# Self products moved between adjacency products, and unread products placed in TensorE's waits

**Profile.** The page is one execution under the profiler, slowest core; times in us unless marked ns, Lnnn a source line. Parts: engine busy times, 40 slices in busy tenths (PEclk is TensorE's granted clock), DMA queues, the critical chain, the costliest instruction groups (busy, mean ns, idle before and its releaser), DMA issues.

```text
span 1718.0 us, 30050 instructions
## 1 busy us (share of the span) xinstructions
PE 1442.1 (84%) x8781; PEld 915.8 (53%) x8781; DVE 1110.5 (65%) x3298; ACT 574.7 (33%) x956; POOL 940.5 (55%) x1273
## 2 busy tenths in 40 slices
PE   5999999977899889979598899929888888888874
PEld 3555555556444375567576687615544444444443
DVE  5999999943633545445422470549888788788776
ACT  1444444421211110110101091215555555555550
POOL 0322222477766777776774000067777777777770
PEclk9999999989899989969577898969999999999997
DMA  4211111110111340120000000064333333333330
GB/s 108 65 60 60 59 59 59 55 21 2 36 47 54 87 110 21 42 56 3 4 2 2 0 2 22 5 81 106 90 88 85 90 87 85 89 88 85 89 99 14
DMA packets 122384, 95.12 MB, mean 55 GB/s; under 512 B 54262, under 2 KB 110355, under 8 KB 122195
## 3 DMA queue, kind: packets, MB, share of 16 engines
q1 hardware_dynamic: 93058, 69.58, 14.3%
q0 software_dynamic: 27648, 24.55, 7.2%
q10 hardware_dynamic: 1608, 0.06, 0.1%
HBM read 72.98 MB, written 21.13 MB: 55 GB/s over the span
## 4 chain that ended last, share of the span: by engine, by line
PE 46%; POOL 22%; DVE 14%; issue 10%; ACT 3%; DMA 3%; POOLq 1%; ACTq 0%; DVEq 0%
POOL adj L602 22%; PE ps L1533 19%; PE ps L1585 6%; DVE H L701 5%; PE ps L1428 3%; PE ps L1627 2%; PE ps L1434 2%; PE ps L1711 2%; PE ps L1559 2%; PE ps L1457 2%; PE ps L1641 2%; PE ps L1731 2%; DVE H L702 2%; ACT adj L1344 2%; PE ps L1675 1%
## 5 line engine op out<-in xcount | busy, mean ns | idle before, releaser
L1731 PE MATMUL ps<-adj 128*128 128x392 f16 x2496 | 436.1, 332 | 85.0 <-DVE adj L1133 85.0
L579 POOL DMA_INDIRECT zst<-in_node_type,zix x416 | 417.7, 1004 | 157.9 <-issue 131.5
L602 POOL DMA_INDIRECT adj<-hv_nodes,H x416 | 409.0, 983 | 129.8 <-issue 125.9
L1731 PEld LDWEIGHTS ps<-adj 128*128 128x128 f16 x2496 | 237.5, 98 | 255.4 <-DVE adj L1133 87.1
L1533 PE MATMUL ps<-adj,H 128*96 128x384 f16 (+3 forms) x1800 | 323.6, 343 | 48.4 <-ACT H L1281 48.4
L1533 PEld LDWEIGHTS ps<-adj,H 128*96 128x96 f16 (+1 forms) x1800 | 207.7, 117 | 158.7 <-issue 60.2
L701 DVE TENSOR_SCALAR H<-dinv_q,big 128x400 f16<-128x400 f16 x784 | 199.6, 314 | 26.6 <-PE ps L1428 26.6
L1428 PE MATMUL ps<-H 128*128 128x400 f16 x784 | 162.6, 339 | 21.2 <-DVE H L702 19.7
L548 POOL COPY big<-big 128x12 f32 x196 | 31.7, 201 | 222.9 <-DVE H L702 184.3
L1428 PEld LDWEIGHTS ps<-H 128*128 128x128 f16 x784 | 81.2, 116 | 105.7 <-issue 60.7
L1224 ACT ACTIVATE adj<-ps 128x400 f32 (+1 forms) x196 | 98.7, 504 | 112.5 <-PE ps L1428 108.8
(11 more groups left out here) (310 smaller groups left out, 1947.4 us busy)
## 6 DMA issues: line engine op xcount, KB each, us to landing
adj<-type_src_rows SPq DMA_DIRECT2D x104, 119.0 KB
adj<-gate_edges SPq DMA_DIRECT2D x104, 96.0 KB
S<-in_edge_attr SPq DMA_DIRECT2D x104, 80.0 KB
zst<-in_node_type,zix POOLq DMA_INDIRECT x416
adj<-hv_nodes,H POOLq DMA_INDIRECT x416
gate_edges<-big SPq DMA_DIRECT2D x26, 192.0 KB
gate_edges<-S SPq DMA_DIRECT2D x26, 192.0 KB, 2.0
relu<-big SPq DMA_DIRECT2D x6, 648.0 KB
```

The costliest lines, as they stand in the source:

```text
L579: g.indirect_dma_start(out=zst[:, j % 2, k:k + 1], out_offset=None, in_=d["node_type"][:, None], in_offset=bass.IndirectOffsetOnAxis(ap=zi ...
L602: g.indirect_dma_start(out=lh[:, b % LB, k, :], out_offset=None, in_=HV_d, in_offset=bass.IndirectOffsetOnAxis(ap=ldst[:, c:c + 1], axis=0 ...
L1731: ins = mm(ps[:, 2 * g_ + c, 0:SH], mst[:, par, k, 2 * FW * g_:2 * FW * (g_ + 1), :].rearrange("p m a -> p (m a)"), ohn[:, par, k, c * SH: ...
```

**Old kernel.**

| | before |
|---|---|
| median of 3 runs | 1717.19 us (1716.57 to 1724.53) |
| the profiled execution: its own time, its span | 1719.73 us, 1718.0 us |
| TensorE busy | 1442.1 us (84%) |
| VectorE busy | 1110.5 us (65%) |
| GpSimd busy | 940.5 us (55%) |
| ScalarE busy | 574.7 us (33%) |
| chain that ended last | TensorE 46%, GpSimd 22%, VectorE 14%, issue 10% |
| mean granted clock of TensorE | 0.922 |

**Task.**

```python
# L0: four graph convolutions, 48 -> 144 -> 432 -> 144 -> 48 features
h = relu(batchnorm(gcn_conv(x, W_in, ...)))             # convolution 0
h = batchnorm(relu(gcn_conv(h, Wc1, ...) + te1))        # convolution 1
h = batchnorm(relu(gcn_conv(h, Wc2, ...) + te2))        # convolution 2
x = x + relu(batchnorm(gcn_conv(h, W_out, ...)))        # convolution 3
# L1: two layers (4 and 5), each with a self product beside the neighbours
def _sage_mean(x, ...):
    agg = segment_sum(x[src], dst)
    h_neigh = agg / maximum(deg, 1.0)[:, None]
    return x @ W_self + h_neigh @ W_neigh + b
# L2: two weighted sums over neighbours (6 and 7)
# L3: a gate for each edge, summed into its source node, then a layer norm
```

**Patch.** A function `keep_awake(n, bank)` issues n matmuls of 128 x 128 by 512 columns from `adj` into a PSUM bank that nobody reads before it is written again. It is called with 4 to 66 of them at places where TensorE waits for other engines, and with one for each node tile of the second fold. `self_product` no longer runs as a block behind the first quarter: `spmm` calls it before each node tile's two products, where it does transposes of group j before tile 4 + 3j and the products of group j before tile 6 + 3j.

```diff
@@ -1514,10 +1514,16 @@
                 with pe.Fori(0, NT - 1) as t:
                     degrees(t)
                 degrees(NT - 1, NC - P * (NT - 1)).then_inc(s["all_deg"], 1)
+            def keep_awake(n, bank=0):
+
+                for _ in range(n):
+                    mm(ps[:, bank, :], adj[:, 0, P:2 * P], adj[:, 0, 512:1024], start=True, stop=True)
+
             pe.wait_ge(s["adj_i"], 1)
             pe.wait_ge(s["g_evac"], NPAIR + 2)
-
-            def spmm(i, q, gi, hview, midway=None):
+            keep_awake(12)
+
+            def spmm(i, q, gi, hview, midway=None, between=None):
 
                 u = UNIT0[i] + (2 * q + gi if GROUPS[i] == 2 else q)
                 m0, m1 = (P * gi, P * gi + P) if GROUPS[i] == 2 else (0, C2P)
@@ -1529,6 +1535,8 @@
                         pe.wait_ge(s["h_ready"], NPART * i + t // 5 + 1)
                     if t == 10 and midway is not None:
                         midway()
+                    if between is not None:
+                        between(t)
                     for c in range(2):
                         ins = mm(ps[0:m1 - m0, bank + c, 0:hw], hview[:, t, :, :, :].rearrange("p g h f -> p (g h f)")[:, m0:m1],
                                  adj[:, t, QCOL[q] + c * hw:QCOL[q] + (c + 1) * hw], start=(t == 0), stop=(t == NT - 1))
@@ -1606,9 +1614,12 @@
                     spmm(i, q, 1, H3)
                     if q % 2 == 0:
                         third_group(i, q // 2)
+                pe.wait_ge(s["spmm_evac"], UNIT0[i] + 7)
+                keep_awake(8, 2 * (UNIT0[i] % 2))
                 feature_blocks(i, 3, rows, m, wv)
 
             def folded(i, rows, m, F):
+                keep_awake(22 if i == 1 else 16)
                 pe.wait_ge(s["fold_t"], i)
                 pe.wait_ge(*((s["w2_in"], 16) if i == 1 else (s["w3_in"], 64)))
                 pe.wait_ge(s["fe_evac"], FE0[i] + 8 * m)
@@ -1619,6 +1630,8 @@
                 for t in range(NT):
                     k = NT * (i - 1) + t
                     p = t // 2
+                    if i == 2:
+                        keep_awake(1)
                     pe.wait_ge(s[f"ring{p % 4}"], 16 * ((i - 1) * len(range(p % 4, NPR, 4)) + p // 4 + 1))
                     if t >= 4:
                         pe.wait_ge(s["cv_evac"], k - 3)
@@ -1627,8 +1640,10 @@
                         ins = mm(ps[:, 4 + t % 4, 0:F], lhs, wreg[0:rows, mi * F:(mi + 1) * F], start=(mi == 0), stop=(mi == m - 1))
                     ins.then_inc(s["cv_done"], 1)
 
+            keep_awake(54)
             feature_conv(1, R2, M2, wreg[:, :].rearrange("p (g f) -> p g f", g=3))
             folded(1, R2, M2, C3)
+            keep_awake(14)
             feature_conv(2, R3, M3, wreg[:, 720:1152].rearrange("p (g f) -> p g f", g=3))
             folded(2, R3, M3, C)
 
@@ -1641,43 +1656,40 @@
                     ins = mm(ps[:, 4 + q % 2, width * j:width * j + width], S[0:rows, q % 2, P * j:P * j + P], wv, start=True, stop=True)
                 ins.then_inc(s["nq_done"], 1)
 
-            def node_conv(i, wv, meanwhile=None):
+            def node_conv(i, wv, between=None):
                 for q in range(4):
-                    spmm(i, q, 0, H1, (lambda: node_tiles(i, q - 1, wv)) if q else None)
-                    if q == 0 and meanwhile is not None:
-                        meanwhile()
+                    spmm(i, q, 0, H1, (lambda: node_tiles(i, q - 1, wv)) if q else None, between if q == 0 else None)
                 node_tiles(i, 3, wv)
 
+            keep_awake(7)
             node_conv(3, comb[0:C2P, :])
+            keep_awake(4)
             bn_sums(1, hY, Hf1, C, s["nq_evac"], 4)
 
-            def self_product(layer, wv):
-
-                if layer == 0:
-                    pe.wait_ge(s["w1_ready"], 5)
-                idf = wreg[:, 288:416]
-
-                def transposes(j):
-                    k = 7 * layer + j
+            def self_product(layer, t):
+
+                wv = wreg[0:C, 3 * C * layer:3 * C * layer + C]
+                j, part = (t - 4) // 3, (t - 4) % 3
+                k = 7 * layer + j
+                if part == 0 and 0 <= j < 7:
+                    if k == 0:
+                        pe.wait_ge(s["w1_ready"], 5)
                     if k >= 2:
                         pe.wait_ge(s["self_evac"], k - 1)
-                    for t in range(4 * j, min(4 * j + 4, NT)):
-                        ins = nc.tensor.transpose(ps[0:C, 4 + k % 2, P * (t % 4):P * (t % 4) + P], hA[:, t, :], idf)
+                    for x in range(4 * j, min(4 * j + 4, NT)):
+                        ins = nc.tensor.transpose(ps[0:C, 4 + k % 2, P * (x % 4):P * (x % 4) + P], hA[:, x, :], wreg[:, 288:416])
                     ins.then_inc(s["tr_done"], 1)
-
-                transposes(0)
-                for j in range(7):
-                    k = 7 * layer + j
-                    if j < 6:
-                        transposes(j + 1)
+                if part == 2 and 0 <= j < 7:
                     pe.wait_ge(s["tr_evac"], k + 1)
-                    for t in range(min(4, NT - 4 * j)):
-                        ins = mm(ps[:, 6 + k % 2, C * t:C * t + C], turned(k)[:, t * P:t * P + P], wv, start=True, stop=True)
+                    for x in range(min(4, NT - 4 * j)):
+                        ins = mm(ps[:, 6 + k % 2, C * x:C * x + C], turned(k)[:, x * P:x * P + P], wv, start=True, stop=True)
                     ins.then_inc(s["self_done"], 1)
 
+            keep_awake(66)
             pe.wait_ge(s["adj_noi"], 1)
-            node_conv(4, wreg[0:C2P, C:2 * C], lambda: self_product(0, wreg[0:C, 0:C]))
-            node_conv(5, wreg[0:C2P, 4 * C:5 * C], lambda: self_product(1, wreg[0:C, 3 * C:4 * C]))
+            node_conv(4, wreg[0:C2P, C:2 * C], lambda t: self_product(0, t))
+            keep_awake(11)
+            node_conv(5, wreg[0:C2P, 4 * C:5 * C], lambda t: self_product(1, t))
 
             pe.wait_ge(s["nq_evac"], 12)
             id16 = ident16
@@ -1719,6 +1731,7 @@
             for k in range(4):
                 ins = nc.tensor.transpose(ps[0:NB, 7, P * k:P * k + P], zf[:, :, k], wreg[:, 288:416])
             ins.then_inc(s["z_turned"], 1)
+            keep_awake(8)
             node_conv(7, comb[0:C2P, :])
 
             def scatter(b, par, first=False, last=False):
```

**Forecast.** TensorE was taken to bound 365 to 1125 us, at half clock where the change acts. Self products 26, fold 5, ramps 12 and batch-norm sums 3, less 3 for overruns, gave 43 us saved: 1674 us, range 1660 to 1689.

**Outcome.** Faster: a run takes 1.7% less time than it did.

The changed kernel takes 1691.79 us, the median of 4 runs (1689.49 to 1694.12), against 1719.61 us of the kernel before, measured beside it: 27.8 us less, a ratio of 0.9831 with a 95% interval from 0.9814 to 0.9848. 1674 us was predicted, with a range from 1660 to 1689.

What follows compares the result with a forecast made beforehand.

Steps and rivals of the forecast that it cites:

- That time saved on TensorE between 365 and 1125 us reaches the end: 365 to 1125 us: TensorE bounds it, VectorE, ScalarE and GpSimd follow, so time saved there should shorten the whole kernel.
- Self products, 26 us: First quarters of layers 4 and 5: full clock between wide adjacency products, 22 against 35 to 36 us, 26 saved together.
- Second fold, 5 us saved: Second fold: 22.66 us at half clock become 11.3, 25 unread products add 5.5, so 5 us saved.
- The strongest way to the slower side: Unread products fail to restore the clock: layer 4's 66 overrun by 12 us, fold's 25 add 11; near 1730 us; slower 0.03.
- Batch-norm sums, 3 us: Batch-norm sums: a gain of 3 us in the forecast's sum.
- Ramps, 12 us: Slow starts after waits: 2.7 us saved twice at feature layers, 1 to 2 us at other filled waits, 12 us together.
- The 3 us taken off for unread products that outlast their wait: Filled waits, such as the 66 products ahead of layer 4: some fills outlast their wait, costing 3 us in all.

**Why the prediction was partly right and its time wrong.**

The kernel gained 27.8 us of the 43 that were forecast, and 1691.8 us lies outside the range of 1660 to 1689. The main cause of the gain is the clock of TensorE in the self products of layers 4 and 5: moved between wide adjacency products they run at a granted clock of 1.00, where before the two first quarters had 0.65 and 0.67. With this move alone, and no unread product, the kernel took 1701.0 us against 1718.8; with the unread products alone it took 1707.1. The main cause of the miss is the second fold, where one unread product per node tile was to hold the clock at full and did not.

- **That time saved on TensorE between 365 and 1125 us reaches the end** held. The stages saved 29.3 us and the span fell by 29.3 us; what stands behind layer 5 took 736.3 us before and 735.7 after.
- **Self products, 26 us.** The mechanism was right, the sum beneath it was not: 22.3 us were saved over the two layers in the traces (67.0 to 55.8 us and 63.3 to 52.2). The forecast set 22 us against the 35 to 36 us of a first quarter before. But that stretch also holds the first 20 adjacency products of the second quarter, which the 22 us lack, and the seventh group has one node tile and not four. The chains of layer 4, before and after, show the 20 products (after, with the last two of the first quarter):

```profile
880.80 6.27 PE ps L1533 x20
887.07 1.27 PE ps L1641 x12
```

```profile
865.63 3.71 PE ps L1541 x22
869.33 1.27 PE ps L1656 x12
```

At the full clock the 20 are 3.3 us, and the three missing tiles of the last group take off 1.3 (three quarters of 1.72): 24 us for the same stretch, where 24.3 and 23.8 were measured. Layer 4 waits 1.2 us for the weights that VectorE prepares, layer 5 1.0 us for the first copy. Nearly all of it is the clock and not hidden waiting: with the self products left as a block, but four wide unread products in each group, the block ran at 1.00 too, and the stretch took 30.2 us, of which 6.0 were the 28 unread products. The adjacency products hold the clock for nothing, as they have to run anyway.
- **Second fold, 5 us saved** (5.9 by its own figures). This is the step that failed: "22.66 us at half clock become 11.3". The fold began at the full clock, where before it had begun at half, but the clock fell some 2 us into it and stayed at half, with one product in each tile. The mean was 0.53, each tile took 1.15 us where it takes 0.85 without the product, and the stage grew from 25.6 to 31.0 us: 10.5 us off the forecast. Without these 25 products the kernel took 1680.1 us, 0.9780 of the kernel before, in place of 0.9831; the fold's own share of that in the traces is 5.9 us. With two per tile it stood at 0.50 and took 38 us. The strongest way to the slower side, as the prediction put it, was thus real in one of its two places. It is not a fixed property either: in one traced execution, that with the unread products in the block, the same fold with one product per tile ran at 1.00 and took 15 us, somewhat less than the 16.8 us of the forecast. Why it held there and fell elsewhere stays open. Its place in the sum should have been a chance, not a gain.
- **Batch-norm sums, 3 us.** No run shows this term. In the trace both halves of the sums ran at half clock, and the stage took 39.3 us instead of 38.0. The first half took 9.7 us before and 11.07 after; in three variants it came out at 7.4, 7.5 and 7.6 us with the same code around it, in two at 10.9 and 11.1, so this term moves from run to run.
- **Ramps, 12 us.** They came, read from the stages of one trace each: 4.6 us in convolution 1, 3.2 in the first fold, 4.3 in convolution 2, 1.7 in convolution 3, together 13.8. The part in convolution 0 was given back, as the second half of its batch-norm sums took 8.27 instead of 6.60 us. The 3 us taken off for unread products that outlast their wait were hardly needed: the 66 ahead of layer 4 ended at 845.07 us, 2.92 us after VectorE's last normalising step began, which is the distance of the kernel before.

The prediction took a busy TensorE at half clock as one that a little more wide work would wake. The Trainium skill, page "TensorE: Matmul & The Clock Gate", Part 1 on the clock gate, describes activity as what releases the half clock. The mixed quarters agree: with the move alone the clock was 0.56 in the first 6 us of layer 4 and then 1.00. The second fold does not: TensorE was busy for 26.88 us of 27 at 0.53, and here the measurement decides. The same part of that page of the Trainium skill warns that one kernel can come out differently from run to run, as the moment at which the clock is judged is not tied to the kernel's start. The traces agree, and by more than a ramp: the same fold once took 15 us and once 27.

**What to carry to other kernels.**

In this kernel a block of narrow fp32 products on its own took TensorE's clock from full to half (0.59 over the block, behind a quarter at 1.00). Put such products between wide ones that have to be done anyway; here that gave 17.8 us for two blocks of 25 transposes and 25 products. Unread products paid in waits that exist: alone they gave 11.7 us, net of what they cost in the second fold. Price them at both clock levels before they go into a stage where TensorE is never idle: in the fold at half clock the first in each tile cost 0.30 us, the second 0.43 us, and neither held the clock. When a stretch of the trace is set against a sum, count the instructions in it first, as it may hold some of the next stage. A busy share near 100% does not tell the clock: read the granted clock of the stage beside it.

**What the runs showed of the hardware that was not expected.**

- TensorE was busy for 35 of 35 us, with two products of 512 columns beside four fp32 passes of 48, and was granted 0.50 throughout, although the fold had begun at the full clock; whether the unread products' stationary operand was sparse or dense made no difference. In the mixed quarter of layer 4, with six products of 384 columns in each 2.76 us, the clock rose from half to full. What tells the two apart was not found.
- The clock of a stage can go either way with the same code: 1.00 or 0.53 in the second fold (15 or 27 us), and 7.4 or 11.07 us for the same batch-norm sums. The six runs of the kernel with unread products and the self products as a block spread over 16 us. That its faster runs are those with a fast fold fits the size, but was not shown.
